# Four layers on one core: the attention's weight fetch moved later in graph step two, and one block of the joint matrix moved ahead by one tile

## The chip, the cores and the metric

One core of a Trainium2 chip runs the whole program. The metric is the device time of one execution in microseconds (us); of several executions the median counts. Nothing is exchanged with other cores.

## The reference, cut to what matters

The input is `x` (2048 rows of 512) and a weighted adjacency `adj` (2048 by 2048). Four graph layers follow each other, each on the row-normalised, rectified `x`, each added back to `x`. The first, cut to what is computed in two steps, and the part of the second that matters here:

```
R = (S + I) / rowsum          # S is adj
for s in range(2):            # graph steps one and two
    logits = (Xa @ W1) @ W2 @ (Xa @ W3).T
    A = softmax(logits kept down to top-p 0.9)
    Xf = R @ Xf ; Xa = A @ Xa
    Z = Z + (Xf @ U1[s] + Xa @ U2[s])
x = x + layernorm(x + Z) * gamma + beta
...
q = h @ W_q.T + b_q ; k = h @ W_k.T + b_k      # attention layer
z = q @ k.T / sqrt(512)
```

The kernel needs q k^T only, so it forms the joint matrix W_q^T W_k (512 by 512) once, with a key row and a query bias from b_q and b_k. `W_q` and `W_k` are 1 MB each.

## The kernel before, in words

`graph_phase` holds the first layer. The 2048 rows are 16 tiles of 128. For each step and tile TensorE (PE) forms a row block of logits (`scores`), VectorE (DVE) takes its maximum (`max`), ScalarE (ACT) its exponential (`exp`). The top-p threshold comes from 21 rounds of bisection over a 128x2048 row: on DVE for batches of tiles (`rnd`, L628), and on ACT, two passes a round (`S` L741, `R` L745), for the tiles 0, 5, 10, 14 and partly 15, its lane. DVE then masks the row (`mask`, L651). PE turns it (`tr`, L841, four groups of four transposes), ACT copies each group out of PSUM (`pt`, L683), and PE multiplies it with the features (`mm`, L960, four groups of four products). ACT copies the sum out (`xa`, L678), and for step two GpSimd (POOL) adds a row to it (`addo`, L578), which SyncE (SP) sends off (`oout`, L530).

Beside it PE forms R @ X for the same tiles (`rel`, L904, L908, L914). The transposed adjacency comes from memory in eight parts of 128 KB a tile (`adj`, L437) through a ring of five buffers: part n is issued by SP once part n-5 has been used. The numbers of an item are step, tile and part: `adj:1.0.5` is part 5 of tile 0 in step two (steps count from 0).

The order of work on each engine is written out in `ORDER`, one list each for PE, ACT, DVE, POOL and SP; every engine walks its own list strictly in order and waits on semaphores. SP issues every transfer. In the list of SP `ein` (L522, 16 transfers of 256 KB) brings back the rows E at the start of step two; then `wqk` (L531 to L536) fetched `W_q`, `W_k` into `U` and the two biases into `w31`. PE uses them in `ku` (L919 to L933, the key row and biases) and `jm` (L934 to L941, the joint matrix in four blocks of 128 rows, each four products), which write the first half of PSUM; ACT empties them (`ke` L809, `je` L815). A product of 32-bit values appears in the trace as two MATMUL records. After the last tile (15) comes the layer norm of the first four tiles on DVE with two square roots on ACT (`sq`), and then a barrier, behind which `project_phase` starts (L1104 on PE).

Of the kernel before, what the change touches and what calls it, by code (L numbers as in the profile page):

```python
# [14 lines left out]
P = 128  # L15
# [119 lines left out]
mm:1.9.0 tr:1.9.2 mm:1.9.1 tr:1.9.3 mm:1.9.2 mm:1.9.3 tr:1.10.0 tr:1.10.1 mm:1.10.0 tr:1.10.2 mm:1.10.1 tr:1.10.3 mm:1.10.2  # L135
mm:1.10.3 ku:1.0 tr:1.14.0 tr:1.14.1 mm:1.14.0 tr:1.14.2 mm:1.14.1 tr:1.14.3 mm:1.14.2 mm:1.14.3 jm:1.0 tr:1.11.0 tr:1.11.1
mm:1.11.0 tr:1.11.2 mm:1.11.1 tr:1.11.3 mm:1.11.2 mm:1.11.3 tr:1.12.0 tr:1.12.1 mm:1.12.0 tr:1.12.2 mm:1.12.1 tr:1.12.3
mm:1.12.2 mm:1.12.3 tr:1.13.0 tr:1.13.1 mm:1.13.0 tr:1.13.2 mm:1.13.1 tr:1.13.3 mm:1.13.2 mm:1.13.3 tr:1.15.0 tr:1.15.1
mm:1.15.0 tr:1.15.2 mm:1.15.1 tr:1.15.3 mm:1.15.2 mm:1.15.3
""",  # L140
# [99 lines left out]
adj:0.15.7 adj:1.0.0 adj:1.0.1 adj:1.0.2 adj:1.0.3 adj:1.0.4 inf:1.1 ein:1.0 ein:1.1 ein:1.2 ein:1.3 ein:1.4 ein:1.5 ein:1.6  # L240
ein:1.7 ein:1.8 ein:1.9 ein:1.10 ein:1.11 ein:1.12 ein:1.13 ein:1.14 ein:1.15 wqk:1.0 adj:1.0.5 adj:1.0.6 adj:1.0.7 adj:1.1.0
adj:1.1.1 adj:1.1.2 adj:1.1.3 adj:1.1.4 inf:1.2 q:1.8 fout:1.0 adj:1.1.5 adj:1.1.6 adj:1.1.7 adj:1.2.0 adj:1.2.1 adj:1.2.2
# [6 lines left out]
adj:1.9.1 adj:1.9.2 adj:1.9.3 adj:1.9.4 inf:1.9 ino:1.3 fout:1.8 q:1.14 adj:1.9.5 adj:1.9.6 adj:1.9.7 adj:1.10.0 adj:1.10.1  # L249
adj:1.10.2 adj:1.10.3 adj:1.10.4 inf:1.10 fout:1.9 ino:1.4 oout:1.3 adj:1.10.5 adj:1.10.6 adj:1.10.7 adj:1.14.0 adj:1.14.1  # L250
adj:1.14.2 adj:1.14.3 adj:1.14.4 inf:1.14 q:1.15 inf:1.11 fout:1.10 adj:1.14.5 oout:1.4 adj:1.14.6 adj:1.14.7 adj:1.11.0
adj:1.11.1 adj:1.11.2 adj:1.11.3 adj:1.11.4 inf:1.12 fout:1.14 adj:1.11.5 adj:1.11.6 adj:1.11.7 adj:1.12.0 adj:1.12.1
adj:1.12.2 adj:1.12.3 adj:1.12.4 ino:1.5 adj:1.12.5 fout:1.11 oout:1.5 adj:1.12.6 adj:1.12.7 adj:1.13.0 adj:1.13.1 adj:1.13.2
adj:1.13.3 adj:1.13.4 inf:1.13 inf:1.15 adj:1.13.5 fout:1.12 adj:1.13.6 adj:1.13.7 adj:1.15.0 adj:1.15.1 adj:1.15.2 adj:1.15.3
adj:1.15.4 ino:1.6 fout:1.13 adj:1.15.5 adj:1.15.6 adj:1.15.7 ino:1.7 fout:1.15 head:1.0 ino:1.8 oout:1.6 ino:1.9 oout:1.7
first:1.0 ino:1.10 oout:1.8 ino:1.14 oout:1.9 ino:1.11 oout:1.10 ino:1.12 oout:1.14 ino:1.13 oout:1.11 ino:1.15 oout:1.12
oout:1.13 x1out:1.0 oout:1.15
""",
# [20 lines left out]
def graph_phase(nc, io, ident, room, query_bias, both_biases, dram, y_dram, x1_dram, tiled):  # L279
# [3 lines left out]
    NT, KT, T = N // P, D // P, 4  # L283
# [9 lines left out]
    with ExitStack() as scope:  # L293
# [39 lines left out]
        psL = [psum[:, 0:N], psum[:, N:2 * N]]  # L333
# [5 lines left out]
        wq, wk = U[:, 0, :, :], U[:, 1, :, :]  # L339
# [21 lines left out]
        set_filled, set_emptied, x1_ready, x1_out = (sem(n) for n in ("set_filled", "set_emptied", "x1_ready", "x1_out"))  # L361
# [465 lines left out]
        def _(pe):  # L827
# [34 lines left out]
            for what, s, i, *rest in listed("PE"):  # L862
# [4 lines left out]
                if what == "scores":  # L867
# [1162 lines left out]
```

## Time and profile before

| | |
|---|---|
| time, median of 3 runs | 2778.62 us (2778.41 to 2779.18) |
| the profiled execution's own time | 2779.31 us |
| its span in the trace | 2777.5 us |
| PE busy | 2512.6 us, 90% |
| DVE busy | 2127.5 us, 77% |
| ACT busy | 1522.9 us, 55% |
| graph step two, in the trace | about 1000.8 to 1615.1 us |

Busy shares are averages over all stages. A row of the timeline has start, duration, engine, line, operation, tiles and, in brackets, the idle time ahead of it with what ended it. The granted TensorE clock has two levels here, written 1.00 (2.4 GHz) and 0.50 (1.2 GHz); a stretch with both shows a value between.

### The profile page before, as it was taken

To read this page: it belongs to the slowest core of one execution; us is meant where nothing else is said; L and a number is where in the kernel's file an instruction comes from. 1 tells how busy PE (TensorE), PEld (TensorE's weight loads), DVE (VectorE), ACT (ScalarE), POOL (GpSimd) and SP (SyncE) were. 2 spreads that over 40 slices of the span, in tenths; PEclk is the share of its full clock that TensorE was granted. 3 is DMA by queue.
4 is the path that set the end of the run, shared out by engine and by line. 5 is a ranking of instruction groups with operands and counts; after the bars stand their busy time and mean duration, and the time that the engine had idled before them with its cause. 6 is when DMAs were issued, how large, how long until landed. Compare 5 with 4: busy or idle time off the path is not lost. (4 is left out here: it accounts for less than half of the span.)

```text
span 2777.5 us, 22879 instructions
## 1 busy us (share of the span) xinstructions
PE 2512.6 (90%) x7880; PEld 1102.7 (40%) x7880; DVE 2127.5 (77%) x2353; ACT 1522.9 (55%) x2453; POOL 377.1 (14%) x276
## 2 busy tenths in 40 slices
PE   5699989898997989999988999999999946999999
PEld 2244434344453433444434444444444422232224
DVE  3699999999975998999999974333343366899883
ACT  2899999999516989998699311111121213120212
POOL 0122112134301221223235100000000000000000
PEclk9799999999998999999998999999999977999999
DMA  3533201110001342222220030222232252011202
GB/s 113 179 123 106 76 28 37 44 44 26 29 18 46 109 159 73 74 70 69 78 82 23 27 137 18 76 84 98 91 113 84 91 220 77 1 47 47 84 9 84
DMA packets 145512, 207.88 MB, mean 75 GB/s; under 512 B 13960, under 2 KB 88584, under 8 KB 139880
## 3 DMA queue, kind: packets, MB, share of 16 engines
q1 hardware_dynamic: 145392, 206.38, 22.9%
q8 instruction: 64, 1.05, 0.2%
q14 instruction: 56, 0.46, 0.1%
HBM read 160.00 MB, written 46.33 MB: 74 GB/s over the span
## 5 line engine op out<-in xcount | busy, mean ns | idle before, releaser
L628 DVE SCALAR_TENSOR_TENSOR g_junk<-g_prob,g_next_trial 128x2048 uint8<-128x2048 f32 x462 | 1095.0, 2370 | 15.5
L745 ACT ACTIVATE g_junk_act<-g_prob,g_neg_trial 128x2048 uint8<-128x2048 f32 x175 | 350.2, 2001 | 3.2
L741 ACT ACTIVATE g_junk_act<-g_prob,g_neg_trial 128x2048 uint8<-128x2048 f32 x175 | 350.0, 2000 | 2.3
L1892 DVE SCALAR_TENSOR_TENSOR e_prob<-e_source,reach,edge 128x2048 f32<-128x2048 f32 (+1 forms) x160 | 298.6, 1920 | 42.8 <-ACT e_source L1806 14.6
L960 PE MATMUL g_psum<-g_B,g_late_room 128*128 128x512 f32 x512 | 243.0, 623 | 29.5 <-ACT g_late_room L683 20.9
L570 POOL TENSOR_SCALAR g_met_trial<-g_next_trial 128x4 f32<-128x4 f32 (+1 forms) x126 | 112.3, 891 | 1113.1 <-DVE g_next_trial L634 772.6
L1923 PE MATMUL e_acc<-e_prob,Wh 128*64 128x512 f32 x1024 | 231.6, 602 | 18.5 <-ACT Wh L1812 17.5
L960 PE MATMUL g_psum<-room,g_late_room 128*128 128x512 f32 x512 | 235.7, 608 | 9.7 <-ACT g_late_room L683 6.3
L571 POOL TENSOR_SCALAR g_next_trial<-g_next_trial 128x4 f32<-128x4 f32 (+1 forms) x126 | 234.7, 1863 | 9.0
L1287 PE MATMUL t_psO<-V,t_PT 128*128 128x512 f32 x512 | 229.3, 595 | 4.7 <-ACT t_PT L1236 4.7
L914 PE MATMUL g_psum<-room,g_adj_T 128*128 128x512 f32 x512 | 226.7, 601 | 2.2 <-DMA g_adj_T<-in_adj_t_dram 2.2
L1272 PE MATMUL t_psL<-hT,qT 128*128 128x512 f32 x512 | 224.2, 596 | 3.9 <-DVE room L1191 2.4
L914 PE MATMUL g_psum<-g_B,g_adj_T 128*128 128x512 f32 x512 | 222.5, 592 | 0.0
L1236 ACT COPY t_PT<-t_psT 128x512 f32<-128x512 f32 x64 | 35.9, 587 | 308.5 <-PE t_psT L1261 308.5
L1191 DVE SCALAR_TENSOR_TENSOR room<-t_psL,row_term,room 128x2048 f32<-128x2048 f32 x16 | 37.6, 2351 | 201.9 <-PE t_psL L1272 188.4
L599 DVE TENSOR_REDUCE g_neg_max<-g_psum 128x1 f32<-128x2048 f32 x32 | 73.1, 2291 | 111.3 <-PE g_psum L883 110.7
L960 PEld LDWEIGHTS g_psum<-g_B,g_late_room 128*128 128x128 f32 x512 | 98.5, 199 | 148.2 <-issue 111.0
L914 PEld LDWEIGHTS g_psum<-room,g_adj_T 128*128 128x128 f32 x512 | 99.1, 194 | 129.1 <-issue 126.1
L1272 PEld LDWEIGHTS t_psL<-hT,qT 128*128 128x128 f32 x512 | 97.7, 191 | 128.1 <-issue 124.8
L914 PEld LDWEIGHTS g_psum<-g_B,g_adj_T 128*128 128x128 f32 x512 | 97.2, 190 | 122.7 <-issue 122.0
L960 PEld LDWEIGHTS g_psum<-room,g_late_room 128*128 128x128 f32 x512 | 96.1, 195 | 121.8 <-issue 111.9
L1923 PEld LDWEIGHTS e_acc<-e_prob,Wh 128*64 128x64 f32 x1024 | 70.8, 138 | 177.2 <-issue 158.4
(218 smaller groups left out, 3094.3 us busy)
## 6 DMA issues: line engine op xcount, KB each, us to landing
g_adj_T<-in_adj_t_dram SPq DMA_DIRECT2D x256, 128.0 KB, 2.3
g_late_room<-in_adj_dram SPq DMA_DIRECT2D x16, 1024.0 KB, 5.2
room<-in_adj_dram SPq DMA_DIRECT2D x16, 1024.0 KB, 8.4
t_adj_T<-in_adj_t_dram SPq DMA_DIRECT2D x16, 1024.0 KB, 6.1
y<-g_late_room SPq DMA_DIRECT2D x32, 256.0 KB, 2.9
g_row_in<-y SPq DMA_DIRECT2D x32, 256.0 KB, 2.9
e_source<-src SPq DMA_DIRECT2D x8, 1024.0 KB, 6.8
g_B<-in_x_dram SPq DMA_DIRECT2D x4, 1024.0 KB, 9.6
```

What stands on the lines that cost most here:

```text
L570: nc.gpsimd.tensor_scalar(met_trial[:, k % 2, 0:w], next_trial[:, k % 2, 0:w], hi, None, ALU.mult).then_inc(choices_set, 1)
L571: nc.gpsimd.tensor_scalar(next_trial[:, (k + 1) % 2, 0:w], next_trial[:, k % 2, 0:w], lo, None, ALU.mult)\
L599: nc.vector.tensor_reduce(neg_max[:, n:n + 1], L(i), AX.X, ALU.max, negate=True).then_inc(max_done, 1)
L628: chain(nc.vector.scalar_tensor_tensor(out=junk[:, :], in0=row, scalar=at[:, m:m + 1], in1=row, op0=ALU.is_ge, op1=ALU.mult, accum_out=mas ...
L741: chain(nc.scalar.activation(junk_act[:, :], row, ACT.Sign, bias=neg_trial[:, :], accum_out=balance[:, :]))
L745: chain(nc.scalar.activation(junk_act[:, :], row, ACT.Relu, bias=neg_trial[:, :], accum_out=excess[:, :]))
L914: mm = nc.tensor.matmul(bank, adj_T[:, m % RING, jj, :], rows[:, j, :], start=False, stop=(j == NT - 1))
L960: mm = nc.tensor.matmul(bank, PT[:, m % 2, jj * P:(jj + 1) * P], rows[:, j, :], start=(j == 0), stop=(j == NT - 1))
L1272: mm = nc.tensor.matmul(psL[:, c * 512:(c + 1) * 512], qT[:, k, i * P:(i + 1) * P], hT[:, k, c * 512:(c + 1) * 512], start=(k == 0), stop= ...
L1287: mm = nc.tensor.matmul(psO[:, :], PT[:, nPT % 4, n * P:(n + 1) * P], V[:, m, :], start=(m == 0), stop=(m == NT - 1))
L1892: nc.vector.scalar_tensor_tensor(out=tile_of(q, j, e), in0=source[:, p % 2, e, lo:hi], scalar=reach[:, j, h:h + 1], in1=edge[:, j, lo:hi], ...
L1923: mm = nc.tensor.matmul(acc[use % RING][e * HID:(e + 1) * HID, :], Wh[:, 2 * p + e, j, :], tile_of(q, j, e)[:, c * C:(c + 1) * C], start=( ...
```

## The change: what it does

Three edits. In SP's list `wqk:1.0` goes from behind `ein:1.15` to behind `oout:1.3`, ahead of `adj:1.10.5`; all four of its transfers move with it. In PE's list the single item `jm:1.0` (four blocks) becomes `jm:1.0` to `jm:1.3` (one block each); block 0 goes ahead of tile 14's transposes, directly behind `ku:1.0`, and blocks 1 to 3 stand where the item was. The branch for `jm` in the PE program does one block, and the wait for ACT's three copies stands ahead of block 2 as before. ACT's list is unchanged.

```diff
-mm:1.10.3 ku:1.0 tr:1.14.0 tr:1.14.1 ... mm:1.14.2 mm:1.14.3 jm:1.0 tr:1.11.0 tr:1.11.1
+mm:1.10.3 ku:1.0 jm:1.0 tr:1.14.0 tr:1.14.1 ... mm:1.14.2 mm:1.14.3 jm:1.1 jm:1.2 jm:1.3
+tr:1.11.0 tr:1.11.1 ...
...
-ein:1.14 ein:1.15 wqk:1.0 adj:1.0.5 adj:1.0.6 adj:1.0.7 adj:1.1.0
+ein:1.14 ein:1.15 adj:1.0.5 adj:1.0.6 adj:1.0.7 adj:1.1.0
...
-... inf:1.10 fout:1.9 ino:1.4 oout:1.3 adj:1.10.5 adj:1.10.6
+... inf:1.10 fout:1.9 ino:1.4 oout:1.3 wqk:1.0 adj:1.10.5 adj:1.10.6
...
                 elif what == "jm":
-                    for m in range(KT):
-                        if m == 2:
-                            pe.wait_ge(set_emptied, 3)
-                        for k in range(KT):
-                            mm = nc.tensor.matmul(psL[0][:, (m + 2) % 4 * 512:((m + 2) % 4 + 1) * 512], wq[:, k, m * P:(m + 1) * P],
-                                                  wk[:, k, :], start=(k == 0), stop=(k == KT - 1))
-                        mm.then_inc(set_filled, 1)
+                    if i == 2:
+                        pe.wait_ge(set_emptied, 3)
+                    for k in range(KT):
+                        mm = nc.tensor.matmul(psL[0][:, (i + 2) % 4 * 512:((i + 2) % 4 + 1) * 512], wq[:, k, i * P:(i + 1) * P],
+                                              wk[:, k, :], start=(k == 0), stop=(k == KT - 1))
+                    mm.then_inc(set_filled, 1)
```

## Rows read from the trace of the kernel before

**Rows 1.** The page: span.

```profile
span 2777.5 us, 22879 instructions
```

**Rows 2.** Windows: stretch, length, PE, PEld, DVE, ACT, POOL busy, clock, DMA share, GB/s.

```profile
990.00:1004.00 14.00, 7.98 (x16) 3.30 (x15) 13.72 (x13) 13.44 (x23) 4.66 (x4) 0.86 0.66 212
1004.00:1016.00 12.00, 10.36 (x21) 4.05 (x19) 11.76 (x14) 11.46 (x19) 2.33 (x2) 0.88 1.06 382
```

**Rows 3.** Timeline of PE at tiles 0 and 1 of step two.

```profile
1004.34 10.02 PE L914 MATMUL g_psum<-room,g_adj_T 128*128 128x512 f32 x20
1016.60 7.11 PE L914 MATMUL g_psum<-room,g_adj_T 128*128 128x512 f32 x12 [2.24 <-DMA g_adj_T<-in_adj_t_dram]
1023.65 1.99 PE L883 MATMUL g_psum<-g_KK,g_q_tile 64*128 64x512 f32 x8
...
1028.21 13.90 PE L914 MATMUL g_psum<-room,g_adj_T 128*128 128x512 f32 x32
```

**Rows 4.** Timeline of SP at the start of step two.

```profile
1004.06 0.43 SPq L534 DMA_DIRECT2D g_U<-in_l_wq_dram  x1
...
1007.53 16.55 SPq L437 DMA_DIRECT2D g_adj_T<-in_adj_t_dram  x8
```

**Rows 5.** Line L437, issues of 1007 to 1012, then of 1268 to 1278.

```profile
DMA to landing us min/median/max: 6.1/7.5/9.0
...
DMA to landing us min/median/max: 2.3/2.4/2.5
```

**Rows 6.** Timeline of DVE: its three idle stretches ahead of L599 in step two.

```profile
1025.78 2.29 DVE L599 TENSOR_REDUCE g_neg_max<-g_psum 128x1 f32<-128x2048 f32 x1 [3.30 <-PE g_psum L883]
...
1100.20 2.29 DVE L599 TENSOR_REDUCE g_neg_max<-g_psum 128x1 f32<-128x2048 f32 x1 [7.01 <-PE g_psum L883]
...
1118.80 2.29 DVE L599 TENSOR_REDUCE g_neg_max<-g_psum 128x1 f32<-128x2048 f32 x1 [1.41 <-PE g_psum L883]
```

**Rows 7.** Timeline of ACT at the end of tile 0's relation.

```profile
1023.84 0.69 ACT L678 ACTIVATE g_c_row<-g_psum,g_inv_degree 128x512 f32<-128x512 f32 x1 [6.31 <-PE g_psum L914]
```

**Rows 8.** Timelines of SP and PE at the fetch's new place (tile 10).

```profile
1261.35 0.43 SPq L530 DMA_DIRECT2D y<-g_late_room  x1
...
1266.84 13.90 PE L914 MATMUL g_psum<-room,g_adj_T 128*128 128x512 f32 x32
```

**Rows 9.** Timeline of PE around tile 14 and the joint matrix.

```profile
1503.05 1.97 PE L841 MATMUL g_psum<-ident,g_prob 128*128 128x128 f32 x8 [4.12 <-DVE g_prob L651]
1506.86 6.27 PE L960 MATMUL g_psum<-g_B,g_late_room 128*128 128x512 f32 x8 [1.84 <-ACT g_late_room L683]
...
1524.15 13.90 PE L939 MATMUL g_psum<-g_U 128*128 128x512 f32 x32
...
1541.89 5.40 PE L960 MATMUL g_psum<-g_B,g_late_room 128*128 128x512 f32 x8 [2.97 <-ACT g_late_room L683]
```

**Rows 10.** Windows, PE alone: stretch, length, PE busy, clock, DMA share, GB/s.

```profile
1498.00:1499.00 1.00, 0.92 (x7) 0.71 0.00 0
```

**Rows 11.** Timelines of DVE and ACT ahead of tile 11's products.

```profile
1534.34 2.35 DVE L651 SCALAR_TENSOR_TENSOR g_prob<-g_prob,g_next_trial 128x2048 f32<-128x2048 f32 x1
...
1541.27 1.05 ACT L683 COPY g_late_room<-g_psum 128x512 f32<-128x512 f32 x2
```

**Rows 12.** Timelines of DVE, ACT, PE and POOL in the last tiles.

```profile
1559.82 1.10 DVE L630 TENSOR_TENSOR g_met<-g_mass,g_goal 128x1 int32<-128x1 f32 x1
...
1591.76 0.17 DVE L53 TENSOR_SCALAR g_rstd<-g_mv 128x4 f32<-128x4 f32 x1
...
1593.12 1.05 ACT L683 COPY g_late_room<-g_psum 128x512 f32<-128x512 f32 x2
...
1593.74 5.40 PE L960 MATMUL g_psum<-g_B,g_late_room 128*128 128x512 f32 x8 [1.98 <-ACT g_late_room L683]
...
1591.84 1.26 POOL L578 TENSOR_TENSOR g_late_room<-g_late_room,g_row_in 128x512 f32<-128x512 f32 x1 [14.85 <-ACT g_late_room L678]
```

**Rows 13.** Timeline of PE: the first work behind the barrier.

```profile
1615.08 3.34 PE L1104 MATMUL p_psT<-ident,room 128*128 128x128 f32 x16 [4.76 <-PEq L293]
```

More of the change, by code:

```diff
@@ L135 @@
 mm:1.9.0 tr:1.9.2 mm:1.9.1 tr:1.9.3 mm:1.9.2 mm:1.9.3 tr:1.10.0 tr:1.10.1 mm:1.10.0 tr:1.10.2 mm:1.10.1 tr:1.10.3 mm:1.10.2
[L136 to L139, printed above, removed]
+mm:1.10.3 ku:1.0 jm:1.0 tr:1.14.0 tr:1.14.1 mm:1.14.0 tr:1.14.2 mm:1.14.1 tr:1.14.3 mm:1.14.2 mm:1.14.3 jm:1.1 jm:1.2 jm:1.3
+tr:1.11.0 tr:1.11.1 mm:1.11.0 tr:1.11.2 mm:1.11.1 tr:1.11.3 mm:1.11.2 mm:1.11.3 tr:1.12.0 tr:1.12.1 mm:1.12.0 tr:1.12.2
+mm:1.12.1 tr:1.12.3 mm:1.12.2 mm:1.12.3 tr:1.13.0 tr:1.13.1 mm:1.13.0 tr:1.13.2 mm:1.13.1 tr:1.13.3 mm:1.13.2 mm:1.13.3
+tr:1.15.0 tr:1.15.1 mm:1.15.0 tr:1.15.2 mm:1.15.1 tr:1.15.3 mm:1.15.2 mm:1.15.3
 """,
@@ L240 @@
 adj:0.15.7 adj:1.0.0 adj:1.0.1 adj:1.0.2 adj:1.0.3 adj:1.0.4 inf:1.1 ein:1.0 ein:1.1 ein:1.2 ein:1.3 ein:1.4 ein:1.5 ein:1.6
-ein:1.7 ein:1.8 ein:1.9 ein:1.10 ein:1.11 ein:1.12 ein:1.13 ein:1.14 ein:1.15 wqk:1.0 adj:1.0.5 adj:1.0.6 adj:1.0.7 adj:1.1.0
+ein:1.7 ein:1.8 ein:1.9 ein:1.10 ein:1.11 ein:1.12 ein:1.13 ein:1.14 ein:1.15 adj:1.0.5 adj:1.0.6 adj:1.0.7 adj:1.1.0
 adj:1.1.1 adj:1.1.2 adj:1.1.3 adj:1.1.4 inf:1.2 q:1.8 fout:1.0 adj:1.1.5 adj:1.1.6 adj:1.1.7 adj:1.2.0 adj:1.2.1 adj:1.2.2
@@ L249 @@
 adj:1.9.1 adj:1.9.2 adj:1.9.3 adj:1.9.4 inf:1.9 ino:1.3 fout:1.8 q:1.14 adj:1.9.5 adj:1.9.6 adj:1.9.7 adj:1.10.0 adj:1.10.1
[L250 to L257, printed above, removed]
+adj:1.10.2 adj:1.10.3 adj:1.10.4 inf:1.10 fout:1.9 ino:1.4 oout:1.3 wqk:1.0 adj:1.10.5 adj:1.10.6 adj:1.10.7 adj:1.14.0
+adj:1.14.1 adj:1.14.2 adj:1.14.3 adj:1.14.4 inf:1.14 q:1.15 inf:1.11 fout:1.10 adj:1.14.5 oout:1.4 adj:1.14.6 adj:1.14.7
+adj:1.11.0 adj:1.11.1 adj:1.11.2 adj:1.11.3 adj:1.11.4 inf:1.12 fout:1.14 adj:1.11.5 adj:1.11.6 adj:1.11.7 adj:1.12.0
+adj:1.12.1 adj:1.12.2 adj:1.12.3 adj:1.12.4 ino:1.5 adj:1.12.5 fout:1.11 oout:1.5 adj:1.12.6 adj:1.12.7 adj:1.13.0 adj:1.13.1
+adj:1.13.2 adj:1.13.3 adj:1.13.4 inf:1.13 inf:1.15 adj:1.13.5 fout:1.12 adj:1.13.6 adj:1.13.7 adj:1.15.0 adj:1.15.1 adj:1.15.2
+adj:1.15.3 adj:1.15.4 ino:1.6 fout:1.13 adj:1.15.5 adj:1.15.6 adj:1.15.7 ino:1.7 fout:1.15 head:1.0 ino:1.8 oout:1.6 ino:1.9
+oout:1.7 first:1.0 ino:1.10 oout:1.8 ino:1.14 oout:1.9 ino:1.11 oout:1.10 ino:1.12 oout:1.14 ino:1.13 oout:1.11 ino:1.15
+oout:1.12 oout:1.13 x1out:1.0 oout:1.15
 """,
```

## The prediction, made before the changed kernel ran

> **What bounds the kernel now.** I read the page first: the whole chain of waits spans 2777.5 us [rows 1]; the profiled execution took 2779.31 us, 1.8 us more than its span and 0.7 us more than the median of the runs shown (2778.62). The change touches step two of the graph layer alone, so I went to the windows of that step. In almost all of it PE, DVE and ACT are busy together, so a stall of one matters only where another waits for it. Two places stand out. In the first 26 us of the step the transfers take every DMA engine: 212 GB/s from 990 to 1004 us and 382 GB/s from 1004 to 1016, DMA share 1.06 [rows 2]. And the timeline of PE has a hole there: tile 0's relation gets through 20 of its 32 records, then waits 2.24 us for a part of the adjacency [rows 3]. The views of DVE and ACT then say who pays: DVE idles 3.30 us until tile 6's scores, which stand behind that relation on PE [rows 6], and ACT idles 6.31 us for the relation's sum [rows 7]. This is a stall of all three engines, with no cover.
>
> **The fetch leaves its old place.** SP issued it at 1004.06, between the 16 E rows and the rest of tile 0's adjacency; part 5 followed at 1007.53 [rows 4] and landed 9.0 us later, the longest of its window, where 2.4 us is the median of an undisturbed stretch [rows 5]. The removed load is 2 x 1.05 MB. At 382 GB/s that is 5.5 us of all engines, so the backlog that ended at about 1016.5 us ends at about 1011.0. SP gains 3.5 us of issue time too, but part 5 must wait for the use of part 0, which is 4 records at the lower clock, 0.86 us each at the most, from 1004.34, so 1007.4 to 1007.8; so I keep its issue at 1007.5. It lands at about 1011.1; PE asks for it at 1014.2. Three microseconds of reserve: the 2.24 us wait goes whole.
>
> What goes with it is the clock. Records at full clock follow each other at (13.90 - 0.59) / 31 = 0.43 us [rows 3]. The 12 records behind the stall took 7.11 us instead of 11 x 0.43 + 0.59 = 5.32, as the granted clock fell to its lower level after the idle time. Without the stall the 21st record starts at 1004.34 + 10.02 - 0.59 + 0.43 = 1014.20 and the relation gives way at 1014.20 + 12 x 0.43 = 1019.36. Tile 6's scores start then, not at 1023.65 [rows 3]: PE is 4.29 us earlier. ACT comes back with the relation's sum, also 4.3 us earlier, since 2.0 of its 6.31 us of idle time remain [rows 7]. DVE is ready at 1022.48, the scores are done at 1021.3, so DVE gains its 3.30 us. What is late next? DVE idles twice more for scores, 7.01 us and 1.41 us [rows 6]. Those scores come 4.3 us earlier, so DVE picks up the missing 1.0 us there (7.01 falls to 6.0) and from 1118.8 us on all three engines run as before, 4.3 us earlier. The later transfers are issued on the progress of these engines and shift too. Below, I keep the old clock times for what then happens. Bounds of this term: nothing, if the wait were the E rows' doing alone, up to 4.3; I take 4.3, since both the bytes and the landing time say so.
>
> **The fetch at its new place.** SP is free after the send at 1261.35, done at 1261.8 [rows 8]. The four issues took 3.5 us (1004.06 to 1007.53) [rows 4], so SP is back at 1265.3, before part 5 of tile 10 can be issued at all: two microseconds into that relation, which starts at 1266.84, at 1268.75. Ahead in the queues are only three 256 KB rows. 2.10 MB at 382 GB/s are 5.5 us, with about 2.3 us of fixed time: landed by 1270 or so, 1273 with the pace of the old place. PE wants part 5 after 20 records, at 1266.84 + 8.6 = 1275.4. Price nothing; cover 2 to 5 us. `ku`, the reader, comes 215 us later.
>
> **Block 0 goes ahead.** PE waits 4.12 us for tile 14's mask [rows 9] and has finished `ku` by then (1498.93). The block is 8 of the 32 records of `jm`, which took 13.90 us: 3.44 us at full clock. But the clock was already going down while `ku` was still running: 0.71 in the stretch from 1498 to 1499 [rows 10]. Half of the block may run at 0.85 us a record, so it takes 3.4 to 6.9 us and I take 5.0: ending at 1503.8, 0.8 us behind the old start of the transposes. That is covered too: ACT copies them only at about 1506.2, when its own round ends, and PE waits 1.84 us for it [rows 9]. What PE wins there is clock: 8 records took 6.27 us; with PE busy until closer to their start, 5.4 (the fourth of rows 9) down to 3.7. With the three blocks left, PE ends them 3.44 + 0.9 = 4.3 us or more earlier, near 1533.6.
>
> Most of this is given back at once. Tile 11's mask starts at 1534.34 and takes 2.35 us [rows 11], so PE, which never waited there, now idles 3.1 us for it. And the products need ACT's copies, which stood behind ACT's lane until 1541.27 [rows 11]; PE already idled 2.97 us for them [rows 9]. ACT gets there earlier only as far as it had waited for PE in tile 14, which is at most PE's win there: 0.9 (5.4 for 6.27) to 2.6 (3.6 for 6.27), less what ACT's own passes lie between. So PE wins 0 to 2.6 us here; I take 1.5, near the middle. From there PE is the pacemaker to the last tile.
>
> The end is held by DVE. Its layer norm asks for the square root at 1591.76 + 0.17 = 1591.93; ACT, which has the table load in front (behind tile 13's sum), answers and copies tile 15's groups at 1593.12; PE's last products start at 1593.74 [rows 12]. With PE 1.5 us earlier, the table is loaded by 1591.5 and the root waits for DVE alone: 1591.93 + 0.2 = 1592.15, so the copies come 0.97 us earlier, and so do DVE's root, PE's products and the barrier, behind which PE starts at 1615.08 [rows 13]. Gain in the tail: 0.97 at the most by this route, 0 at the least if PE's 1.5 us are lost to the clock, and -0.9 if POOL gets in the way. I take 0.9, near the upper end, because 1 us of lead on PE is enough to reach it.
>
> POOL is the doubt. Its add for tile 13 ran at 1591.84 while DVE stood idle; 1.5 us earlier it runs beside DVE's statistics. Beside an earlier add, DVE's two-input operation on a single element a partition took 1.10 us [rows 12]; nearly all of that must be waiting, so such a meeting costs about 0.9. The Trainium skill (GPSIMD Engine Reference, Specifications) says that GpSimd's path to SBUF is shared with VectorE, and that they contend when a VectorE instruction has two SBUF inputs or uses a two-port mode. The trace agrees for the two-input case (1.10 us). The statistics have one input; by the rule they go free and the tail keeps its 0.9, without it 0.9 goes and nothing is left.
>
> **The sum.** 4.3 + 0.9 = 5.2 us: 2779.31 - 5.2 = 2774.1 for the profiled execution, 2778.62 - 5.2 = 2773.4 as a median. That is 0.19%. About 0.2% (5.6 us) is what a measurement of this kernel can tell from no change, so the forecast sits just inside it.
>
> **The rivals.** A: *the tail gives nothing*. The early 4.3 us stand; PE's lead at tile 11 is eaten by a slow clock, or POOL's add holds DVE. For it: three places where PE idled 2 to 4 us were followed by slow products, 5.40 and 6.27 us instead of 7 x 0.43 + 0.59 = 3.6 [rows 9, 12]. Against: ACT's waits do go. 2774.3, or 2775.2 if the meeting comes on top of no gain. B: *the early stall stays*, because 4.2 MB of E rows alone hold part 5. For it: 212 GB/s were already running before the fetch [rows 2]. Against: 5.5 us of transfer are gone and only 2.24 were waited. Then 0.9 is left: 2777.7. C: *slower: the fetch stalls tile 10*. It is then the same burst ahead of the same kind of part; PE waits, ACT's copies come late, its lane 15 ends late, and DVE waits with it: its three masks end at 1534.34 + 3 x 2.46 = 1541.7, the lane at 1541.3 [rows 11], 0.4 us of slack. The price is the delay plus 1.8 us of slow clock; it overtakes the 5.2 us gained once part 5 lands 3.4 us after its need, at 1278.8. At 100 GB/s instead of 382 the fetch would last until 1262 + 21 = 1283: 7.6 + 1.8 = 9.4 lost, 2782.8. Against: 382 GB/s were reached at the old place, with more in flight. D: *one slow stretch fewer in the last tile*. Its first products took 5.40 us at the lower clock [rows 12]; at the higher level 3.6. Then some 1.7 more are gained, if DVE's layer norm, which runs beside, ends early enough: 2771.7. Against: PE idles longer ahead of them than before, which made them slow.
>
> **How the numbers follow.** Forecast 0.50, A 0.20, B 0.10, C 0.08 (with what else could make it slower), D 0.12. The likeliest is 2773.4. The range leaves out C and a little at either end: 2771.7 (D) to 2777.7 (B). Faster by over 0.2%, below 2773.1: D, and 0.4 of the forecast's own half, whose spread of some 0.7 us reaches over the line: 0.32. Within 0.2%: the other 0.30, with A and B: 0.60. Slower: 0.08.
>
> **What would show it.** In the changed trace: no idle of PE inside tile 0's relation and 32 records without a slow stretch in the second part; DVE's 3.30 us ahead of tile 6's maximum gone, its next wait near 6.0; the landing of part 5 about 4 us; no idle inside tile 10's relation with part 5 at 2.4 to 6 us; a block of 8 records between `ku` and tile 14's transposes, an idle of some 3 us ahead of tile 11's; the barrier 5.2 us earlier. The prediction is wrong if PE still waits in tile 0, if the lead of 4.3 us is not the same on all three engines at 1120 us and at 1490 us, or if the stretch behind the barrier changes at all.

## The result, and the profile after

| | before | changed |
|---|---|---|
| median, 20 runs each, taken together | 2777.18 us (2773.91 to 2780.11) | 2770.28 us (2762.65 to 2779.13) |
| the profiled execution | 2779.31 us | 2770.69 us |
| its span | 2777.5 us | 2768.9 us |

The ratio is 0.9975, with an interval of 0.9969 to 0.9982: 5.0 to 8.6 us faster, 6.9 by the medians. The forecast was 5.2 us faster, 2773.4 us. Of the 8.3 us between 2778.62 and 2770.28, 1.4 are the baseline: the three runs shown beforehand lay in the upper part of the spread. The gain itself came out 1.7 us larger than forecast. The changed kernel's runs lie 16.5 us apart, far more than the gain, so one execution of either kernel says little, and every profile below is read by stretches. Among the runs of the experiments one of the kernel before took 3360.6 us and one of `near` 7896.91, with no cause on record; neither moves a median by more than 0.4 us, and both are left out where runs are pooled.

TensorE (PE) in the changed kernel, in the order of time: the start of step two, tile 3's relation, tile 10's, then from `ku` to tile 14, tile 11's first products, tile 15's, and the work behind the barrier. The columns are start, duration, engine, line, operation, tiles, records, and the idle time ahead. Lines behind 943 have a number one lower than before.

```profile
998.80 2.04 PE L904 MATMUL g_psum<-room,ident 128*128 128x512 f32 x2 [6.03 <-issue]
...
1002.35 15.19 PE L914 MATMUL g_psum<-room,g_adj_T 128*128 128x512 f32 x32
1017.47 1.99 PE L883 MATMUL g_psum<-g_KK,g_q_tile 64*128 64x512 f32 x8
...
1260.10 13.90 PE L914 MATMUL g_psum<-room,g_adj_T 128*128 128x512 f32 x32
...
1491.62 1.03 PE L931 MATMUL g_psum<-g_w 128*128 128x1 f32 x8
1492.51 5.38 PE L938 MATMUL g_psum<-g_U 128*128 128x512 f32 x8
1497.73 1.04 PE L841 MATMUL g_psum<-ident,g_prob 128*128 128x128 f32 x8
1500.77 3.70 PE L959 MATMUL g_psum<-g_B,g_late_room 128*128 128x512 f32 x8 [2.01 <-ACT g_late_room L683]
...
1534.13 5.32 PE L959 MATMUL g_psum<-g_B,g_late_room 128*128 128x512 f32 x8 [3.94 <-ACT g_late_room L683]
...
1586.06 3.70 PE L959 MATMUL g_psum<-g_B,g_late_room 128*128 128x512 f32 x8 [2.13 <-ACT g_late_room L683]
...
1605.69 3.64 PE L1103 MATMUL p_psT<-ident,room 128*128 128x128 f32 x16 [4.75 <-PEq L293]
```

Against [rows 3], tile 0's relation is one unbroken row of 32 records. Its first records still run at the lower clock (15.19 us, where 13.90 is the full rate). Tile 10's relation, ahead of which the fetch now stands, has no idle time either. Tile 14's first products take 3.70 us instead of 6.27 [rows 9], and tile 15's 3.70 instead of 5.40 [rows 12].

SyncE (SP) at the fetch's new place; the landing of the adjacency parts issued from 1007 to 1012 us (parts 6 and 7 of tile 0 and the first of tile 1) and of the eight issued from 1262 to 1275 (parts 5 to 7 of tile 10 and the five behind them); and windows of 1254 to 1262 us:

```profile
1254.04 0.43 SPq L534 DMA_DIRECT2D g_U<-in_l_wq_dram  x1
...
1262.01 2.04 SPq L437 DMA_DIRECT2D g_adj_T<-in_adj_t_dram  x2
...
DMA to landing us min/median/max: 2.3/2.3/2.4
...
DMA to landing us min/median/max: 2.3/2.3/2.8
...
1254.00:1258.00 4.00, 4.00 (x7) 1.58 (x6) 3.90 (x6) 3.57 (x7) 0.00 (x0) 0.56 0.82 268
1258.00:1262.00 4.00, 4.00 (x14) 2.09 (x13) 3.93 (x4) 3.32 (x5) 3.71 (x2) 1.00 1.00 368
```

The fetch fills all DMA engines at 368 GB/s (share 1.00 from 1258 us on) and is over at about 1262 us, as the next part of the adjacency is issued. The parts issued from there on land in 2.3 to 2.8 us, as in an undisturbed stretch. Part 5 of tile 0 was issued at 1005.56 us; the landings from 1001 to 1011, part 5 among them, take 2.6 us at the most.

VectorE (DVE) at tile 9's scores, and DVE, ScalarE (ACT) and GpSimd (POOL) in the last tile:

```profile
1092.33 2.29 DVE L599 TENSOR_REDUCE g_neg_max<-g_psum 128x1 f32<-128x2048 f32 x1 [4.51 <-PE g_psum L883]
...
1584.00 1.26 POOL L578 TENSOR_TENSOR g_late_room<-g_late_room,g_row_in 128x512 f32<-128x512 f32 x1 [14.69 <-ACT g_late_room L678]
...
1584.09 1.20 DVE L53 TENSOR_SCALAR g_rstd<-g_mv 128x4 f32<-128x4 f32 x1
...
1583.88 1.28 ACT L65 ACT_TABLE_LOAD   x1
1585.32 0.20 ACT L65 ACTIVATE g_rstd<-g_rstd 128x4 f32<-128x4 f32 x1 [0.16 <-DVE g_rstd L53]
1585.44 1.05 ACT L683 COPY g_late_room<-g_psum 128x512 f32<-128x512 f32 x2
```

The wait that was 7.01 us [rows 6] is 4.51, not 6.0: the scores of tile 9 came earlier by more than those of tile 6 did.

**Where the time went.** Step two can be cut along DVE, which is busy nearly throughout. The four stretches run from the start of tile 0's relation (the L904 row) to DVE's maximum of tile 9, to its mask of tile 11, to its mask of tile 15, and to PE's first work behind the barrier. The table is worked out from the start times in the timelines of all profiles of these four kernels; "fetch" and "block" are the kernels with one part of the change alone, and what stands in brackets is the run.

| kernel (profile) | to max 9 | to mask 11 | to mask 15 | to barrier | sum |
|---|---|---|---|---|---|
| before, as shown ahead | 99.41 | 434.14 | 52.04 | 28.70 | 614.29 |
| before (before_again) | 99.55 | 433.93 | 52.03 | 28.65 | 614.16 |
| before (before_third) | 97.47 | 434.40 | 52.02 | 25.99 | 609.88 |
| block (block_only) | 97.29 | 434.71 | 52.24 | 29.49 | 613.73 |
| block (block_only_again) | 97.14 | 433.16 | 52.03 | 28.16 | 610.49 |
| fetch (fetch_only) | 93.51 | 434.24 | 53.27 | 29.49 | 610.51 |
| fetch (fetch_only_again) | 93.47 | 433.70 | 52.05 | 26.98 | 606.20 |
| fetch (fetch_only_timed_again) | 93.49 | 434.45 | 53.06 | 29.49 | 610.49 |
| changed | 93.53 | 434.35 | 52.03 | 26.98 | 606.89 |
| changed (again) | 93.52 | 434.31 | 52.04 | 26.98 | 606.85 |
| changed (again_third) | 93.53 | 434.22 | 52.04 | 26.94 | 606.73 |
| changed (changed_timed_again) | 93.40 | 434.41 | 52.04 | 26.87 | 606.72 |

The barrier stands 9.39 us earlier in the changed trace than in that of before. Of these, 2.0 had been gained when the step began (998.80 against 1000.79, behind code that did not change) and belong to no edit; 7.4 arose in the step. The table shows how loose even the 7.4 is: with before_third as the partner it would be 3.0. Behind the barrier 0.8 us are lost again, since the span is only 8.6 us shorter; no edit reaches there, and the step that began 2.0 us early shows that stretches without an edit move by that much.

Between the trace shown ahead and the changed one, the 7.40 us lie as follows: 5.88 up to the maximum of tile 9, -0.21 and 0.01 in the two stretches behind it, and 1.72 in the last. The last is, within 0.02 us, what tile 15's first products took less (3.70 instead of 5.40).

### The profile page after: what moved, and what is told of

It is laid out like the page before. It is cut to its first block and busy times, and to the rows that moved or that the text cites. A ratio compares the mean times of both kernels' runs of the same rounds, so it can differ in the third digit from the quotient of the medians.

```text
span 2768.9 us, 22879 instructions
## 1 busy us (share of the span) xinstructions
PE 2502.6 (90%) x7880; PEld 1098.7 (40%) x7880; DVE 2128.2 (77%) x2353; ACT 1522.9 (55%) x2453; POOL 444.1 (16%) x276
## 3 DMA queue, kind: packets, MB, share of 16 engines
q8 instruction: 64, 1.05, 0.2%
## 5 line engine op out<-in xcount | busy, mean ns | idle before, releaser
L570 POOL TENSOR_SCALAR g_met_trial<-g_next_trial 128x4 f32<-128x4 f32 (+1 forms) x126 | 176.8, 1403 | 1042.4 <-DVE g_next_trial L634 709.9
L1922 PE MATMUL e_acc<-e_prob,Wh 128*64 128x512 f32 x1024 | 231.6, 602 | 18.5 <-ACT Wh L1811 17.5
L599 DVE TENSOR_REDUCE g_neg_max<-g_psum 128x1 f32<-128x2048 f32 x32 | 73.0, 2291 | 103.2 <-PE g_psum L883 102.7
```

Source lines behind the costliest of these rows:

```text
L570: nc.gpsimd.tensor_scalar(met_trial[:, k % 2, 0:w], next_trial[:, k % 2, 0:w], hi, None, ALU.mult).then_inc(choices_set, 1)
L1922: mm = nc.tensor.matmul(acc[use % RING][e * HID:(e + 1) * HID, :], Wh[:, 2 * p + e, j, :], tile_of(q, j, e)[:, c * C:(c + 1) * C], start=( ...
```

## The experiments

**The two halves alone.** `fetch_only` takes the change's SP list with the old PE list and the old `jm` branch; `block_only` takes the rest.

```diff
 fetch_only (list of SP; list of PE as before)
-ein:1.15 wqk:1.0 adj:1.0.5
+ein:1.15 adj:1.0.5
-oout:1.3 adj:1.10.5
+oout:1.3 wqk:1.0 adj:1.10.5
 block_only (list of PE; list of SP as before)
-ku:1.0 tr:1.14.0
+ku:1.0 jm:1.0 tr:1.14.0
-mm:1.14.3 jm:1.0 tr:1.11.0
+mm:1.14.3 jm:1.1 jm:1.2 jm:1.3 tr:1.11.0
```

> Only the fetch is moved, the joint matrix stays one item behind tile 14. Theory 1 (backlog): the stall of PE in tile 0's relation goes, 2.2 us of wait and 1.8 us of slow clock, so the scores of tile 6 start 4.2 us earlier against the start of that relation, as in the changed kernel; time 4 to 5 us below the kernel before, and tile 14's products keep the 6.3 us of the kernel before. Theory 2 (block): a good part of the 6.9 us comes from the block, and this kernel gains 3 us or less. Theory 3 (chance): which idle times are followed by the slow clock differs from run to run, and the times of single runs follow their granted clock; then the medians still differ by 4 to 5 us.

> Only the block is moved, the fetch stays behind the E rows. Theory 1: the stall of tile 0 is there as before (about 2.2 us and a slow stretch); the block fills the wait ahead of tile 14's transposes, but most of it is given back as idle time ahead of tile 11's; 1 to 2 us below the kernel before. Theory 2: 3 us or more. If the lane of ACT ends 1.5 us earlier and DVE does not, the gain at the barrier is 0.2 to 1 us plus, at times, one slow stretch of 1.7 us.

Measured beside each other (kernel before: 2777.39 us): `fetch_only` 2773.68 us, ratio 0.9987 (0.9978 to 0.9997); `block_only` 2775.05 us, ratio 0.9991 (0.9982 to 1.0). The fetch alone has the whole early gain: tile 6's scores start 18.64 us into the step (22.86 before, 18.67 in the changed kernel). Yet its barrier is 3.8 us earlier, not 7.4. PE from `ku` to tile 14, the end of ACT's lane, and DVE's line L619, which reads it:

```profile
1492.98 1.03 PE L931 MATMUL g_psum<-g_w 128*128 128x1 f32 x8
1496.64 1.97 PE L841 MATMUL g_psum<-ident,g_prob 128*128 128x128 f32 x8 [2.63 <-DVE g_prob L651]
1502.13 6.62 PE L960 MATMUL g_psum<-g_B,g_late_room 128*128 128x512 f32 x8 [3.52 <-ACT g_late_room L683]
...
1536.70 0.29 ACT L754 ACTIVATE g_lane_floor<-g_neg_trial,g_factor 128x1 f32<-128x1 f32 x1
...
its engine sat idle before it (us, times) until:
  ACT g_lane_floor L754: 1.6, 1
```

With the block left behind, the lower clock falls on the transposes (1.97 against 1.04 us) and on tile 14's products (6.62 against 3.70). ACT waits for those products, its lane for tile 15 ends late, and DVE, now 4 us or more earlier than before, stands 1.6 us for it: the third stretch grows to 53.27. In `block_only` DVE is late anyway and the third stretch is 52.24, so the rescue of tile 14 buys little.

The rows of L754 measure ACT's lane: one ends its tile 14, the next its tile 15. Before, and then in the changed kernel:

```profile
1492.84 0.29 ACT L754 ACTIVATE g_lane_floor<-g_neg_trial,g_factor 128x1 f32<-128x1 f32 x1
...
1541.07 0.29 ACT L754 ACTIVATE g_lane_floor<-g_neg_trial,g_factor 128x1 f32<-128x1 f32 x1
...
1486.75 0.29 ACT L754 ACTIVATE g_lane_floor<-g_neg_trial,g_factor 128x1 f32<-128x1 f32 x1
...
1533.31 0.29 ACT L754 ACTIVATE g_lane_floor<-g_neg_trial,g_factor 128x1 f32<-128x1 f32 x1
```

That is 48.23 us before and 46.56 changed. It took 46.54 to 46.57 in each of the nine profiles with block 0 right behind `ku` (all of the changed kernel and of `block_only`, and `near`, `warm` and `extra` below), and 47.66 to 48.58 in each of the eight without. On the lane the block is worth 1.1 to 2.0 us, with or without the fetch moved.

**The fetch at a third place.** `near` puts the fetch right behind tile 0's last part, some 7 us later in the step than its old place and 245 us earlier than in the changed kernel. The diff is against the changed kernel.

```diff
-ein:1.15 adj:1.0.5 adj:1.0.6 adj:1.0.7 adj:1.1.0
+ein:1.15 adj:1.0.5 adj:1.0.6 adj:1.0.7 wqk:1.0 adj:1.1.0
-oout:1.3 wqk:1.0 adj:1.10.5
+oout:1.3 adj:1.10.5
```

> As the changed kernel, but the fetch stands only three issues behind its old place: behind parts 5 to 7 of tile 0 and ahead of tile 1's first part. Theory 1: what counts is that parts 5 to 7 are ahead of the fetch in the queues; the stall goes as with the far place, parts 0 to 4 of tile 1 have 10 us of reserve, and the time is that of the changed kernel within 1 us. Rival: it is the load of that stretch as a whole that counts, part of the stall moves to tile 1's relation, and 2 to 4 us of the gain are lost.

2772.43 us, ratio 0.9976 (0.9965 to 0.9987). Its stretches are 93.49, 434.25, 52.03 and 27.05 us, those of the changed kernel. Its median is 1.4 us above the changed kernel's on the same chip (below), where 1 us was expected at the most; with 8 and 9 runs that spread over some 7 us each, this does not tell the two apart. What matters is that the fetch is no longer ahead of parts 5 to 7; how far it moves is worth nothing that can be seen.

**The changed kernel once more**, on the same chip:

> The changed kernel once more, on the same chip as the others, to have all four against the kernel before under the same conditions. Theory 1: 5 to 7 us below it. Theory 3: its single runs spread over several us, and those with a higher granted clock are the shorter ones; the profile shows a different set of slow stretches than the first profile of the same kernel.

2771.02 us, ratio 0.9978 (0.9968 to 0.9989). The gain is 6.4 us here, where it was 6.9 above.

**Taking the lower clock away in the tail.** `warm` adds products that nobody reads, on the same operands as the joint matrix: four ahead of tile 11's transposes, four behind the second group, two ahead of tile 15's products. The diff is against the changed kernel.

```diff
-tr:1.11.0 tr:1.11.1 mm:1.11.0
+wm:1.11.4 tr:1.11.0 tr:1.11.1 wm:1.11.4 mm:1.11.0
-tr:1.15.1 mm:1.15.0
+tr:1.15.1 wm:1.15.2 mm:1.15.0
```

> The changed kernel with products that nobody reads put into three idle stretches of PE: four ahead of tile 11's transposes, four behind the first two of them, two ahead of tile 15's products. They write the PSUM bank that the tile's own products overwrite. Theory 1 (the clock sets part of the tail): tile 11's first products fall from 5.3 to 3.6 us, PE reaches tile 15 some 1.7 us earlier, and POOL's add for tile 13 then runs beside DVE's statistics instead of beside the tensor_scalar at L53, which falls from 1.20 to 0.17 us; the barrier comes 1 us earlier than in the changed kernel. Rival: DVE holds the end, whatever PE does, and the statistics are held as the tensor_scalar was: no gain, within 0.3 us.

2768.73 us (before, on that chip: 2777.68), ratio 0.9964 (0.9951 to 0.9978). This is the fastest median of any kernel with more than one run, though its interval (5 runs) overlaps that of the changed kernel. PE at tile 11's first products and at tile 15's, DVE's statistics with L53, and POOL's add:

```profile
1533.68 3.70 PE L963 MATMUL g_psum<-g_B,g_late_room 128*128 128x512 f32 x8 [0.44 <-ACT g_late_room L683]
...
1584.61 3.70 PE L963 MATMUL g_psum<-g_B,g_late_room 128*128 128x512 f32 x8 [1.03 <-ACT g_late_room L683]
...
1580.77 2.45 DVE L51 BATCH_NORM_STATS2 g_stats<-g_prob 128x6 f32<-128x512 f32 x4
...
1583.67 0.17 DVE L53 TENSOR_SCALAR g_rstd<-g_mv 128x4 f32<-128x4 f32 x1
...
1581.93 1.27 POOL L578 TENSOR_TENSOR g_late_room<-g_late_room,g_row_in 128x512 f32<-128x512 f32 x1 [13.04 <-ACT g_late_room L678]
```

Tile 11's products take 3.70 instead of 5.32 us. PE's lead puts POOL's add beside the statistics instead of beside L53; the statistics keep their 2.45 us and L53 falls from 1.20 to 0.17. The fourth stretch is 25.95, 1.0 us shorter than in the changed kernel. It takes both, the lead and a free L53: ACT's table load, which follows tile 13's sum and so PE, ends here at 1583.09, ahead of L53. That L53 is not enough by itself is shown below (`again_third`).

**The kernel before, once more**, on the same chip:

> The kernel before once more, to see which of its slow stretches were chance. If the slow stretch at 1082 us of the first profile was chance, the relation of tile 3 takes 13.9 instead of 15.05 us here, and tile 9's scores start 95.2 us behind the start of tile 0's relation, as in the kernel with the block alone, not 97.3. The stall in tile 0 and the 5.4 us of tile 15's first products should be there again; the barrier stands 612.5 to 614.3 us behind that start.

2776.89 us in one run. Its profile repeats the first one of before within 0.25 us in all four stretches; tile 3's relation takes 14.93 us here (15.05 in the first).

**A fetch that is not hidden.** `extra` puts four more transfers of 1.05 MB, memory to memory and read by nobody, ahead of the fetch at its new place.

```diff
 elif what == "wqk":
+    for n in range(2):
+        for name in ("l1_wq", "l1_wk"):
+            sp.dma_start(spare[n][name]..., io[name]...).then_inc(spare_in, 16)
     ...
```

> The changed kernel with two more copies of both weight matrices, from memory to memory, issued ahead of the fetch at its new place: 4.2 MB more in the queues, their result unused. Theory 1 (a backlog ahead of adjacency parts stalls PE, wherever it stands): the burst of 6.3 MB lasts 16 us or more from 1254, past the 1268.7 us at which tile 10 wants its part 5; PE waits 3 us or more there, with some 1.8 us of slow clock behind it. Through ACT's copies the delay should reach DVE at the lane of tile 15, and the barrier comes 3 to 8 us later than in the changed kernel. Rival: PE's idle time ahead of tile 11 (7 us) swallows it, and the barrier moves by less than 1 us.

2782.35 us in one run, 4.7 above the kernel before. SP and PE at tile 10:

```profile
1258.25 1.49 SPq L540 DMA_DIRECT2D g_U<-in_l_wq_dram  x1
1259.78 5.44 SPq L540 DMA_DIRECT2D g_U<-in_l_wk_dram  x1
1265.27 3.30 SPq L542 DMA_DIRECT2D g_w<-in_l_bq_dram  x1
...
1279.72 7.08 PE L921 MATMUL g_psum<-room,g_adj_T 128*128 128x512 f32 x12 [9.21 <-DMA g_adj_T<-in_adj_t_dram]
```

PE stands 9.21 us and then runs 12 records in 7.08, as at the old place. The barrier is 10.0 us behind the changed kernel's (616.89 against 606.89 us into the step), more than the 3 to 8 expected. Nothing later swallows such a stall, so rival C's mechanism is real, and only the cover of the new place keeps it away.

**The block ahead of `ku`.** `swap` exchanges the two items (and has ACT's `ke` wait for one count more, and PE wait for the fetch and the exponentials ahead of the block).

```diff
-ku:1.0 jm:1.0 tr:1.14.0
+jm:1.0 ku:1.0 tr:1.14.0
```

> The changed kernel with block 0 ahead of the key row and the biases instead of behind them. Theory 1 (the thin products of the biases, 128x1, start the slow stretch): the block takes 3.6 us instead of 5.4, the slow clock begins behind the biases and reaches into tile 14's transposes; tile 14's first products start when ACT's copy comes, unchanged. Rival: the slow stretch comes from the idle time behind it alone, and the block takes 3.6 us while the transposes keep their 1.04 us too.

2773.18 us in one run. PE, and what L619 waited for:

```profile
1486.27 3.60 PE L941 MATMUL g_psum<-g_U 128*128 128x512 f32 x8
...
1496.63 1.03 PE L931 MATMUL g_psum<-g_w 128*128 128x1 f32 x8
1497.52 1.50 PE L841 MATMUL g_psum<-ident,g_prob 128*128 128x128 f32 x8
...
1502.35 6.62 PE L962 MATMUL g_psum<-g_B,g_late_room 128*128 128x512 f32 x8 [3.33 <-ACT g_late_room L683]
...
  ACT g_lane_floor L754: 1.6, 1
```

The same eight records of the block run at full rate here (3.60 us), and what stands behind `ku` runs slowly again: transposes 1.50, products 6.62, the wait of 1.6 us is back, and the sum is 609.39. So it is not more work on PE ahead of tile 14 that helps. The slow stretch begins at the one-column products of `ku`, and the block helps by standing right behind them and taking it (5.38 us instead of 3.60) in a place where PE has time.

**Tail products on the kernel before, and both kernels once more.** `warm15_on_before` adds only the two unread products ahead of tile 15's to the kernel before; `before_third` and `again_third` are the two kernels as they are.

> The kernel before with two products that nobody reads in the wait ahead of tile 15's products, nothing else. Theory 1 (the slow stretch of the last tile is a price of its own): these products fall from 5.40 to 3.7 us and the barrier comes 1.7 us earlier against the start of tile 0's relation, 612.5 instead of 614.2. Rival: the layer norm on DVE or its store ends as late as PE, and the barrier moves by less than 0.5 us.

> The kernel before, a third profile. If the slow stretches of tile 3's relation and of tile 15's products belong to the kernel, both are there for the third time (99.4 us from the start of tile 0's relation to tile 9's maximum, and 5.40 us); if they are chance, at least one should be missing.

> The changed kernel, a third profile. If it is chance that tile 15's products run at the full clock, one of the three profiles should show 5.40 instead of 3.70 us. The step from the start of tile 0's relation to the barrier: 606.9 us, or 608.6 with the slow stretch.

One run each: 2775.7, 2768.35 and 2766.51 us; the run of before that they share took 2771.66. The added products gave tile 15 the rate of 3.70 us, and the four stretches were 97.26, 432.94, 52.06 and 26.91 us, 609.17 in all; but the kernel before had that rate by itself, this time:

```profile
1081.19 13.90 PE L914 MATMUL g_psum<-room,g_adj_T 128*128 128x512 f32 x32
...
1589.92 3.70 PE L960 MATMUL g_psum<-g_B,g_late_room 128*128 128x512 f32 x8 [2.13 <-ACT g_late_room L683]
```

These are tile 3's relation and tile 15's products in before_third. In the first profile of before the one had been a row of 15.05 us, the other of 5.40 [rows 12]:

```profile
1083.10 15.05 PE L914 MATMUL g_psum<-room,g_adj_T 128*128 128x512 f32 x32
```

Both slow stretches that I had first put down to the order of the kernel before are missing here in the same kernel.

`again_third` has a second thing to say, on DVE and ACT in the last tile:

```profile
1582.97 0.17 DVE L53 TENSOR_SCALAR g_rstd<-g_mv 128x4 f32<-128x4 f32 x1
1584.41 0.18 DVE L55 RECIPROCAL g_rstd<-g_rstd 128x4 f32<-128x4 f32 x1 [1.27 <-ACT g_rstd L65]
...
1582.88 1.28 ACT L65 ACT_TABLE_LOAD   x1
1584.17 0.20 ACT L65 ACTIVATE g_rstd<-g_rstd 128x4 f32<-128x4 f32 x1
```

L53 took 0.17 us in this profile of the changed kernel, just ahead of POOL's add, and yet the fourth stretch is 26.94 us, as in the profiles where it took 1.09 to 1.21. The root waited for ACT's table load instead.

**Is the block worth anything?** A second look at the fetch alone:

> The kernel with the fetch alone moved, once more; only its profile is wanted. Counted from the start of tile 0's relation in graph step two, four marks on VectorE: the maximum of tile 9, the mask of tile 11, the mask of tile 15, and the barrier on TensorE. The first profile of this kernel had the stretches 93.51, 434.24, 53.27 and 29.49 us; the changed kernel, in three profiles, 93.5, 434.2 to 434.4, 52.0 and 26.9 to 27.0. Theory 1 (with joint block 0 left behind tile 14, the slow clock that starts with the one-column products falls on tile 14's products, ScalarE's lane of tile 15 ends late and VectorE waits for it): the third stretch is again 53.2 to 53.4 with a wait of about 1.6 us at L619, tile 14's last products take 6.3, and the barrier is at 610 to 611. Theory 2 (the slow stretches fall at random from execution to execution, and one profile of this kernel proves nothing): the third stretch is 52.0, the fourth 26 to 27, and the barrier is at 607 to 608. Either way the first stretch is 93.5.

2766.03 us in one run, the sum 606.20: the wait at L619 is gone, and the tail is that of the changed kernel. Its PE timeline shows `ku`'s products slow earlier (1.85 us for the row that took 1.03) and tile 14's a little less so (5.72, starting after 2.29 us of idle time). By this profile theory 2 held. One profile against one decides nothing here, so both halves were timed again with the changed kernel on one chip:

> The kernel with the fetch alone moved, timed once more beside the changed kernel. Its two profiles disagree on the tail of graph step two: from the mask of tile 11 to the barrier 82.8 us in the one, 79.0 in the other, where the changed kernel has 79.0 in three profiles. Theory 1 (the block ahead is worth some 2.5 us in most executions, since with the fetch alone the slow clock usually falls on tile 14's products and then VectorE waits for ScalarE's lane): the median is 2 to 3 us above that of the changed kernel of this call, at 2773 to 2774, and the profile has the wait of 1.6 us at L619 and 82 to 83 us of tail. Theory 2 (the block ahead is worth nothing in itself or what the prediction gave it, 0.9 us, and the earlier medians of 2773.7 against 2771.0 differ by the scatter of about ten executions each): the two medians lie within 1 us of each other, and the profile has no such wait.

> The changed kernel once more. Both theories: 2769 to 2772 us, first stretch of VectorE in graph step two (start of tile 0's relation to the maximum of tile 9) 93.5 us, tail from the mask of tile 11 to the barrier 79.0 us as in its three earlier profiles. Against theory 1 would be a tail of 82 to 83 us here, against theory 2 that this kernel is always at 79.0 while the fetch alone is not.

> The kernel with the block alone ahead, timed once more. Its one profile had the stall of tile 0 (first stretch 97.3 us) and a tail of 81.7 us; the kernel before has tails of 80.7, 80.7 and 78.0 us. Theory 1 (the block is worth 2.5 us): 2774 to 2775, a ratio to the kernel before below 1. Theory 2 (worth nothing to 0.9 us): 2776 to 2778, with the interval of the ratio holding 1. The sum of the two parts' gains is then to be the gain of the whole: 6.2 to 6.9 us; if it is not, the parts help each other.

Before 2776.5 us; fetch alone 2773.59, ratio 0.9991 (0.9982 to 1.0); changed 2771.56, ratio 0.9984 (0.9975 to 0.9993); block alone 2774.86, ratio 0.9997 (0.9988 to 1.0006). The changed kernel's gain is 4.9 us here. The fetch alone is 2.0 us above it, and its profile has the wait at L619 again (1.4 us). For the block alone the interval reaches 1 in the first timing and holds it in this one. Theory 1 is nearer, with a part of theory 2 in it: the kernel with the fetch alone does reach the short tail, in one profile of three, while the changed kernel had it in four of four.

All runs of these experiments put together, medians: before 2776.98 (65 runs), block alone 2774.96 (22), fetch alone 2773.62 (23), changed 2771.02 (21). The fetch is worth 3.4 us, the block 2.0, both 6.0. The block on top of the fetch is worth 2.6; resampling the runs gives 0.5 to 4.3 for it (on either of the two chips alone the interval also holds 0), so that it is worth something is likely, and its size is open. That the parts help each other is what the profiles suggest (0.6 and 3.8 alone, 7.4 together, in the first three), but the medians only say that they add up.

## Why the prediction missed, step by step

**What bounds the kernel: right.** The stall in tile 0's relation was uncovered on all three engines, and it went from each of them. One reading was loose: the transfers take every DMA engine in the second of the two windows only (share 1.06); from 990 to 1004 us the share is 0.66 [rows 2].

**The early term, 4.3 us: right at its place.** Tile 6's scores start 4.19 us earlier in the step (4.29 forecast), DVE's 3.30 us are gone, and ACT's 6.31 [rows 7] are 2.13. That it is one clean quantity was wrong. In the profiles with the stall those scores start at 22.86, 22.98, 22.61, 22.42, 20.74 and 20.58 us; in all others at 18.5 to 18.7. The clock's part of 1.8 us behind the stall is paid in some executions only. Rival B is out.

**"From 1118.8 us on all three engines run as before, 4.3 us earlier": failed.** At tile 9 DVE was 5.9 us earlier, and the wait of 7.01 us fell to 4.51, not to 6.0. The missing 1.5 us are a slow stretch at tile 3's relation, 60 us behind the stall, where nothing was edited: 15.05 us instead of 13.90, and 0.6 more in the products of L908 ahead of it. In other profiles it stands a little earlier. These are the rows ahead of tile 3's relation in `block_only_again`, where the changed kernel has 1.13 and 1.02 us and the relation itself takes 13.90 in both:

```profile
1077.55 2.03 PE L904 MATMUL g_psum<-room,ident 128*128 128x512 f32 x2 [2.96 <-ACT g_late_room L678]
1079.37 1.86 PE L908 MATMUL g_psum<-g_row_in,g_diag 128*128 128x512 f32 x2
```

At the one place or the other it is in four of the six profiles with the stall (in the relation in before and before_again, ahead of it in `block_only_again` and `warm15_on_before`) and in none of the eleven without. Chance alone would seldom give that, so it seems to go with the stall; why, no run here shows. I had said that I keep the old clock times for what comes later; that is the assumption that broke. It cuts both ways: the change of the first stretch is 3.6 to 6.2 us, depending on which profile of the stall and which without it are compared, and the profile that the forecast was made from is one of the two dearest.

**The sign that I had named did appear.** The prediction was to be wrong if the lead was not 4.3 us on all three engines at 1120 and at 1490 us. Counted from the start of the step it is 5.8 us on PE and DVE at the former. At the latter it is 4.1 us on PE (the first products of `ku`) and on ACT (the end of its lane for tile 14, 492.05 against 487.95), but 5.6 on DVE (its mask of tile 14). DVE has run ahead of the two engines that it will wait for.

**The new place costs nothing: right.** The parts behind the fetch landed in 2.3 to 2.8 us. The landing in tile 0 fell to between 2.3 and 2.6, where I had said about 4: the backlog of the E rows was gone sooner than the byte count gave. SP's four issues took 2.3 us at the new place, not 3.5.

**The tail, 0.9 us: the failed term of the sum.** The step that failed is "with PE 1.5 us earlier, the table is loaded by 1591.5 and the root waits for DVE alone", which was to bring ACT's copies of tile 15 forward by 0.97 us. They start 6.74 us behind DVE's mask of tile 15 before and 6.73 changed: that route gave nothing. PE did not get its 1.5 us of lead over DVE. The block did end ACT's lane 1.7 us sooner (48.23 against 46.56), near the 1.5 forecast, but DVE had run ahead by as much, so the lane and tile 11's first products come 5.8 us earlier in the step, and DVE's mask of tile 11 comes 5.7 earlier. What the tail gained instead is rival D's 1.7. By medians the block is worth 2.0 alone and 2.6 on top of the fetch, where 0.9 was forecast. In detail:

- Tile 14's products were to go from 6.27 to between 5.4 and 3.7 us; they went to 3.70. The block itself took 5.38 (5.0 forecast).
- The gain was traced over PE into tile 11 and the last tile. The path that decides is another, and I had it only as the slack of rival C: ACT's lane. Once the fetch has moved, DVE is far enough ahead to wait for that lane, 1.4 to 1.6 us in `fetch_only` and `swap`. The block ends the lane earlier. So the 4.3 us from the fetch would not have arrived whole without the block; by the medians 3.4 of them do. The 0.4 us of slack that I counted there should have been counted in the main sum, where it was a limit on the early gain, not in a rival alone.
- Rival D came true in the profile: tile 15's products took 3.70 instead of 5.40. It did so in each of the four profiles of the changed kernel and in `near`, `extra` and `swap`, which have both parts of the change too; of the eight profiles that lack one part or both, it did so once in before and once in `fetch_only`, and in neither of `block_only`. That speaks for a part of the change in it. The idle time ahead doesn't decide it: 2.13 us went with 3.70 in before_third and with 5.40 in block_only_again. What does decide it stays open, and so does how much of these 1.7 us belongs to the change.

**POOL's add: the statistics went free, and the instruction behind them did not.** The Trainium skill (GPSIMD Engine Reference, Specifications) puts the contention on VectorE instructions with two SBUF inputs or in a two-port mode. The statistics, with one input, took 2.45 us beside the add in `warm`, as without it: the trace agrees. But in the changed kernel the add met L53, one input of 128x4, and it took 1.20 us instead of 0.17 [rows 12]. Whether that operation ran in a two-port mode no run here shows. That cost the kernel next to nothing: ACT's table load ended at 1585.16 us, and the root waited only 0.16 more for L53. In `again_third` L53 took 0.17, and the stretch was no shorter. So the doubt did not decide the tail; the table load did, and PE was not early enough to move it.

**Rival C: right to stay improbable.** The mechanism works as described (`extra`), but the fetch was over 6.7 us before part 5 was needed: 20 records after 1260.10, at 1268.7, against 1262.

**"If the stretch behind the barrier changes at all"** was no test of the prediction: it changed by 0.8 us, and the code ahead of step two by 2.0, with no edit in either.

**The range.** Its lower end was rival D's 2771.7, measured from a baseline of 2778.62 that stood 1.4 us above the median of 20. With that baseline at 2777.18 the forecast would have been 2772.0 and the lower end of the range 2770.3, where 2770.28 was measured: that the result lies outside is the baseline's doing, as much as the tail's. The gain itself was 6.9, 6.4 and 4.9 us in three measurements, and 5.2 lies among them. Of the 1.7 us that the first is larger, the tail's term is the likeliest part.

## What to carry to other kernels

When a stall goes, ask next which engine's lead will run into which wait: a slack that was harmless (0.4 us between DVE's masks and ACT's lane) becomes the limit of the gain, and an edit that looks minor may be what lets the gain through. Here it paid to put work with time to spare directly behind the products that were followed by the lower clock, so that it, and not the next product on the path, runs slowly. Where slow clock stretches come and go, one profile of before prices a stall only within some microseconds (3.6 to 6.2 here), so a second and a third profile of the kernel before are worth more than a finer reading of the first.

## What the runs showed that I had not expected

- The same program has its slow stretches in different places from execution to execution: tile 15's products at 5.40 or 3.70 us, the scores of tile 6 at 22.9 or 20.6 us. The Trainium skill (TensorE: Matmul & The Clock Gate, Part 1: The HAM clock gate) says that the gate watches TensorE in a rhythm that runs free of the program, so that the same kernel differs between runs. The traces fit that in part: the same kernel does differ, but two of its stretches go closely with the edit (tile 3's slow one in four of six profiles with the stall and none of eleven without; tile 15's fast one in seven of seven with both parts of the change and two of the eight others). Over 148 runs of nine kernels, before and changed among them, time falls as the mean granted clock rises (correlation -0.86, about 2.1 us for 0.001 of the clock); over the first 20 of the changed kernel, from 2779.13 us at 0.960 to 2762.65 at 0.965.
- Without the stall the first stretch repeats within 0.13 us in all eleven profiles (93.40 to 93.53); with it, it varies by 2.4 us (97.14 to 99.55). Taking out a wait also took out scatter.
- The clock fell while PE was busy without a gap. The one-column products of `ku` were followed by a slow stretch whatever stood behind them: the block at 5.38 us, or transposes and products at 1.50 and 6.62.
- A deep DMA queue held the engine that issues. With five and six transfers of 1.05 MB issued within 5 us, single issues on SP took 5.44 and 3.30 us in `extra`, where the same issues take 0.71 and 0.55 in the changed kernel, so part 5 of tile 10 was late partly because SP could not issue it.
